# Two feature groups per transposing event, from the second stage on, in a pairwise recommendation tower

### What is the reference?

```python
# e: 1024 rows x 32 fields x 64 numbers, each field looked up in its own table
e = jnp.stack([tbl_0[ids[:, 0]], ..., tbl_31[ids[:, 31]]], axis=1)
p = e[:, ROW]; q = e[:, COL]            # the 496 pairs of fields
kp = jnp.einsum('bpj,ipj->bpi', p, kernel)   # a 64x64 matrix for each pair
z = jnp.sum(kp * q, axis=-1)            # 1024 x 496
h = jnp.concatenate([z, dense_ctx], axis=1)
h = jnp.maximum(h @ W_top1 + b_top1, 0.0)
h = jnp.maximum(h @ W_top2 + b_top2, 0.0)
y = h @ W_top3
```

### What was edited?

From the second stage on an event holds two groups: four transposes into the 512 columns of `tr_ps`, then one copy of 512 columns. There are 24 events in these stages instead of 48, behind every second sum instead of every sum (the last of them ahead of unit 221 instead of 225). The number of transposes and of gathers, the batches of four units, and the first stage up to unit 39 stay.

```diff
-STAGES = (1, 1, 1, 1)
+STAGES = (1, 2, 2, 2)
...
-TRANSPOSE_AT = [0, 0, 0, 1, 2, 4, 7, 10, 13, 16, 19, 23, 27, 31, 35, 39, 43, 47, 51, 55, 59, 61, 65, 69, 73, 77, 81,
-                85, 89, 93, 97, 101, 105, 109, 113, 117, 121, 123, 127, 131, 135, 139, 143, 147, 151, 155, 159, 163,
-                167, 171, 175, 179, 183, 185, 189, 193, 197, 201, 205, 209, 213, 217, 221, 225]
+TRANSPOSE_AT = [0, 0, 0, 1, 2, 4, 7, 10, 13, 16, 19, 23, 27, 31, 35, 39, 43, 51, 59, 65, 73, 81, 89, 97, 105, 113,
+                121, 127, 135, 143, 151, 159, 167, 175, 183, 189, 197, 205, 213, 221]
```

### What does the profiler show before the change?

The page is one execution under the profiler, slowest core; times in us unless marked ns, Lnnn a source line. Parts: engine busy times, 40 slices in busy tenths (PEclk is TensorE's granted clock), DMA queues, the critical chain, the costliest instruction groups (busy, mean ns, idle before and its releaser), DMA issues.

```text
span 503.6 us, 10124 instructions
## 1 busy us (share of the span) xinstructions
PE 468.7 (93%) x4308; PEld 303.7 (60%) x4308; DVE 303.3 (60%) x300; ACT 70.3 (14%) x154; POOL 232.1 (46%) x249
## 2 busy tenths in 40 slices
PE   9667999999989999999889999999899999999997
PEld 6342566766746666776556766766466666674442
DVE  5332467777727777777646777777477677872000
ACT  1011111011112110111111111011121101011122
POOL 4754555556554555666635656656455500000000
PEclk9958999999988999999979999999799999999999
DMA  7332244433110111111101111111114100000000
GB/s 237 88 94 80 69 111 150 111 105 95 22 35 19 26 32 23 22 33 22 35 13 32 23 30 22 23 33 22 33 24 155 32 7 1 12 3 1 0 1 0
DMA packets 16513, 23.62 MB, mean 47 GB/s; under 512 B 5778, under 2 KB 9618, under 8 KB 16340
## 3 DMA queue, kind: packets, MB, share of 16 engines
q1 hardware_dynamic: 8080, 14.72, 9.5%
q0 software_dynamic: 7808, 8.01, 8.2%
q10 hardware_dynamic: 580, 0.23, 0.2%
HBM read 20.85 MB, written 0.00 MB: 41 GB/s over the span
## 4 chain that ended last, share of the span: by engine, by line
PE 89%; another core or an unknown queue 5%; issue 5%; ACT 1%; ACTq 0%
PE kp L572 50%; PE z_ps L589 25%; PE kp L610 6%; PE tr_ps L556 5%; PE kp L616 3%; PE kp L623 0%; ACT L417 0%; ACT pair L417 0%; ACT prod L461 0%; ACTq L409 0%; ACTq L407 0%; ACTq L408 0%; ACTq L406 0%
## 5 line engine op out<-in xcount | busy, mean ns | idle before, releaser
L509 DVE TENSOR_TENSOR prod<-kp,pair 128x1024 f32<-128x1024 f32 x224 | 262.1, 1218 | 145.4 <-PE kp L572 90.9
L399 POOL DMA_INDIRECT raw<-in_tbl,ids_sb x244 | 231.6, 949 | 171.6 <-PE tr_ps L556 107.9
L572 PE MATMUL kp<-pair,k_sb 64*128 64x256 f32 x1984 | 258.4, 395 | 11.4 <-issue 9.8
L572 PEld LDWEIGHTS kp<-pair,k_sb 64*128 64x128 f32 x1984 | 199.7, 191 | 58.6 <-issue 35.5
L589 PE MATMUL z_ps<-prod,ones_sel 128*32 128x256 f32 x1984 | 132.6, 390 | 7.1 <-issue 6.6
L589 PEld LDWEIGHTS z_ps<-prod,ones_sel 128*32 128x32 f32 x1984 | 60.7, 111 | 68.8 <-issue 27.6
L417 ACT ACTIVATE pair<-tr_ps 128x256 f32<-128x256 f32 x63 | 24.1, 383 | 290.3 <-PE tr_ps L556 269.9
L556 PE MATMUL tr_ps<-ident,raw 128*128 128x128 f32 x122 | 29.1, 309 | 11.9 <-ACT pair L417 7.1
L556 PEld LDWEIGHTS tr_ps<-ident,raw 128*128 128x128 f32 x122 | 13.2, 145 | 36.9 <-issue 29.4
L519 DVE TENSOR_TENSOR prod<-kp,pair 128x512 f32<-128x512 f32 x48 | 30.3, 681 | 1.6 <-remote 1.2
L610 PE MATMUL kp<-z_sb,k_sb 128*128 128x512 f32 x64 | 28.0, 595 | 0.0
(11 more groups left out here) (15 smaller groups left out, 20.3 us busy)
## 6 DMA issues: line engine op xcount, KB each, us to landing
k_sb<-in_kd SPq DMA_DIRECT2D x14, 512.0 KB
raw<-in_tbl,ids_sb POOLq DMA_INDIRECT x244
pair<-pair SPq DMA_DIRECT2D x32, 64.0 KB
k_sb<-in_small SPq DMA_DIRECT2D x6, 256.0 KB
k_sb<-in_w SPq DMA_DIRECT2D x1, 1024.0 KB
hot_ids_sb<-in_hot_ids SPq DMA_DIRECT2D x3, 256.0 KB, 4.7
k_sb<-in_kd SPq DMA_DIRECT2D x3, 256.0 KB
z_sb<-in_dense SPq DMA_DIRECT2D x1, 512.0 KB
```

The lines of the kernel that those rows point to most:

```text
L399: nc.gpsimd.indirect_dma_start(raw[:, r % RAW_RING, i, n, :], None, tables[f], bass.IndirectOffsetOnAxis(ap=ids_sb[:, 2 * b + i, f:f + 1], ...
L509: nc.vector.tensor_tensor(prod[:, u % PROD_RING, :, :].rearrange("p q (i n) -> p (q i) n", i=UNIT_SLOTS), kp[u % KP_RING][:, :, :].rearran ...
L572: last = nc.tensor.matmul(kp[u % KP_RING][:, q, i * WIDTH:(i + 1) * WIDTH], k_sb[rows, x, :], pair[rows, group_place(st, owner // 2), :], ...
```

### What were the times without the change?

| what | value |
|---|---|
| time, median of 3 runs | 506.32 us (504.68 to 506.59) |
| the profiled execution | 505.44 us |
| its span | 503.6 us |
| TensorE busy (matmuls) | 468.7 us, 93% |
| VectorE busy | 303.3 us, 60% |
| ScalarE busy | 70.3 us, 14% |
| GpSimd busy | 232.1 us, 46% |
| share of TensorE in the chain that ended last | 89% |
| products (line 572) | 1984 matmuls, 258.4 us |
| sums (line 589) | 1984 matmuls, 132.6 us |
| transposes (line 556) | 122 matmuls, 29.1 us |
| copies out of the transposes (line 417) | 63 of 256 columns, 383 ns each |

### What was predicted before the run?

The prediction took TensorE to bound the kernel. From 506.3 us it took 4.3 us, made of 3.5 us for the extra loss per event and the fixed price of under 1 us, giving 502.0 us, range 495.5 to 507.5 us.

### What happened to the run time?

The edit cost 21.5% of the run time.

The changed kernel takes 614.22 us (median of 10 runs, 610.89 to 617.8), against 505.78 us for the kernel before (10 runs, 503.3 to 507.5) beside it: 1.215 times as long, with a 95% interval of 1.212 to 1.219.

What follows compares the result with a forecast made beforehand.

Steps and rivals of the forecast that it cites:

- TensorE sets the end: Whole kernel: TensorE is busy for 93% of the span and holds 89% of the chain that ended last.
- VectorE has room: Steady cycle: VectorE, busy for 60%, was said to have room there.
- the longer copies on ScalarE cost nothing: Copies of 512 columns instead of 256: counted as nothing, with ScalarE busy for 14% and groups transposed ahead of use.
- The fixed price of an event: Event's own work, 0.37 us where gathers are over: only some 0.03 us is fixed, so 24 fewer save under 1 us.
- the other 0.39 us: Mid-kernel cycles: an event costs 0.76 us there, 0.39 us more than its own work.
- come once with each event: Case for the extra 0.39 us mid-kernel: 24 fewer events save 9.4 us; a little under half counted, 3.5 us.
- follow the gathers: Other case for the extra 0.39 us mid-kernel: it follows the gathers, whose number stays, and saves nothing.
- The strongest way to a slower time: Ring of four groups holding two events: GpSimd's eight gathers start later, TensorE waits 0.15 us at 24 events, giving 510 us.

### Why was the prediction wrong?

The prediction was 502.0 us, in a range of 495.5 to 507.5 us; the kernel takes 614.2 us. The main cause: an event of two groups frees two places of the ring at once, so GpSimd issues eight indirect gathers back to back instead of four, and TensorE stalls until the rows of such a run are in. With the gathers split again into two runs of four, and nothing else undone, the changed kernel took 499.5 us, against 504.7 us for the kernel before; with runs of eight put into the kernel before, and no event merged, that one took 608.5 us.

- *TensorE sets the end, VectorE has room, the longer copies on ScalarE cost nothing.* This held. TensorE holds 84% of the chain that ended last in the changed kernel too, and with the gathers left out from the second stage on it took 458.6 us with the same events and the same copies.
- *The fixed price of an event is 0.03 us, so 24 fewer events save under 1 us.* Right in kind, too small. Without gathers, an event of two groups adds 0.59 us to a cycle, and two events of one group 2 x 0.37 = 0.74 us. That is 0.15 us for each event removed, or 3.6 us in all (an estimate). The step took the price of a transpose from busy times, which overlap, and not from starts.
- *A cycle in the middle of the kernel takes 6.28 us instead of 5.52 us and 0.37 us for the event; the other 0.39 us come once with each event, or follow the gathers, and then nothing changes.* This is the step that failed. The loss does follow the gathers, but by the length of a run of them and not by their number. A run of four is issued in 4.7 us, about when the sum is over, and costs some 0.4 us. A run of eight is issued in 9.7 us, well into the next products, which then take 9.9 us instead of 3.65 us. The number of gathers stayed, and for eight of them the loss grew from 2 x 0.39 = 0.78 us to some 6.3 us, eightfold.
- *The strongest way to a slower time is that the eight gathers come later and TensorE waits for rows, at 0.15 us for each event.* It looked at GpSimd's eight gathers, but for another wait, and at a price that no row gave. TensorE's only idle time ahead of transposes in the changed kernel is 4.3 us behind a copy of ScalarE, so no event waited for its rows; the products between two events stalled. The trace of the kernel before had the price: at the start of its second stage stand eight gathers in a row, and VectorE idles for 7.78 us, until after their end. The prediction read the steady cycles only.

The clock is a part of the loss and not its start: in one pair of cycles of the changed kernel it was granted at full, 2.4 GHz, until TensorE began to issue only a few matmuls at a time, and at half, 1.2 GHz, for the 4.56 us after that. That costs some 2.4 of the 6.45 us lost in that pair (an estimate).

With plain DMAs of the same size in place of the gathers, the changed kernel took 457.9 us when SyncE issued them and 455.6 us when GpSimd did, as without any. So the amount of traffic into the memory that TensorE reads doesn't make the loss. The Trainium skill says so too: its page "SBUF — State Buffer", section "SBUF: two separate sides", has engine ports and DMA ports apart, so that a DMA isn't slowed by compute work nor compute work by a DMA. The runs with plain DMAs agree, with 457.9 us against 458.6 us without. With indirect ones TensorE loses about 6 us per run of eight; whether their transfers do that or what GpSimd does to issue them, no run shows, so for a kernel with gathers the measurement decides.

What holds TensorE while GpSimd works through a run of indirect DMAs is not settled. The timeline shows VectorE getting its operand late (6.19 us of idle time, ended by no engine that the profile names) as well as TensorE issuing a few matmuls at a time, so it looks like matmuls that are not reported as done; that is a reading, and no run isolates it. Nor is it shown that the indirect form matters apart from the length: eight plain DMAs were issued in 4.2 us (GpSimd) or 4.7 us (SyncE), eight indirect ones in 9.7 us, and no plain run of that length was measured. In 17 of the changed kernel's 22 runs of eight gathers, TensorE comes back not when the last gather has been issued but within 0.25 us of the end of its last row transfer, about a microsecond later.

### What carries over to other kernels?

When a change frees buffers in larger portions, look at the engine that refills them: the work it does stays the same, but comes in longer runs. A loss that shows as idle time of the engine with no named cause is best laid beside what the other engines do at that moment; here it ended in most runs about a microsecond after GpSimd's last gather was issued, as its rows arrived. Before pricing such a run, search the old trace for a place where it already happens.

### What did the runs show of the hardware?

Indirect DMAs from GpSimd are not free for TensorE, even when TensorE doesn't wait for their rows: leaving them out of three of four stages brought the changed kernel to 458.6 us, 43.5 us under the kernel before beside it. Some 3.6 us of that are the events saved (an estimate); GpSimd is busy for only 46% of the span of the kernel before. In the steady cycle of the kernel before TensorE's own work with an event is 5.9 us (5.52 + 0.37), and the cycle takes 6.25 to 6.28 us. The four gathers in it, one each 1.25 us, don't set that pace, as GpSimd waits some 1.6 us behind them for the next event. Runs of four with pauses of 1.5 to 1.8 us so cost about 0.4 us each, runs of eight some 6.3 us. Plain DMAs of the same size, 192 of them, cost nothing measurable from either engine, in runs that were issued in half the time.
